# Layer 2 of a four-layer graph network: two kinds of blocks interleaved chunk by chunk, sums four chunks behind

### Which function is being tuned?

```python
def _L2_gnn_ref(x, edge_index, W_key, b_key, W_query, b_query, W_value, b_value, W_skip, b_skip):
    k = x @ W_key + b_key
    q = x @ W_query + b_query
    v = x @ W_value + b_value
    src, dst = edge_index[0], edge_index[1]
    gate = jax.nn.sigmoid(k[dst] + q[src])
    msg = gate * v[src]
    agg = jax.ops.segment_sum(msg, dst, num_segments=N_NODES)
    return agg + x @ W_skip + b_skip
```

### What does the change do?

Layer 2 now takes a kept and the following fresh block as one pair of 14 steps, kept chunks on even steps and fresh ones on odd steps; the 25th kept block stands alone at the end. One-hots get 14 buffers, `gated` and `halves` seven each. `add_up` comes four steps after `meet`. The one-hots of a fresh chunk are made three to four steps before its `meet`. POOL makes the f16 remainders of fresh chunks alone; those of kept chunks are made on DVE (`second_half`). A kept block sums into one PSUM bank and a fresh one into another, and one DVE reduction per block (`keep`) takes the place of one ACT copy and two DVE additions.

```diff
+MIX = 2 * NC
+LAG = 4
-        hots_c = [carve(73.5 + 5.25 * c, HOTS, bf16) for c in range(NC)]
+        hots_c = [carve(kb, HOTS, bf16) for kb in [73.5 + 5.25 * i for i in range(9)] + [24.5, 29.75, 49, 54.25, 59.5]]
-        gated = [carve(122.5 + 3.5 * i, CH * D) for i in range(3)]
-        halves = [carve(124.25 + 3.5 * i, 2 * CH * D, f16) for i in range(3)]
+        gated = [carve(122.5 + 1.75 * i, CH * D) for i in range(NC)]
+        halves = [carve(134.75 + 1.75 * i, 2 * CH * D, f16) for i in range(NC)]
+        def kind_of(j, s):
+            if last_pair(j):
+                return "slots", s
+            return ("natural" if s % 2 else "slots"), s // 2
+        def hot_of(j, s):
+            kind, c = kind_of(j, s)
+            return 2 * c + (kind == "natural")
 # SyncE: loads
-                        if not isinstance(n, int) or n > 0:
-                            sp.wait_ge(agg_made if kept else pre_made, n * NC + (PLACES + c + 1 - NC))
+                    if not isinstance(j, int) or j > 0:
+                        sp.wait_ge(agg_made, j * MIX + (PLACES + to + 1 - MIX))
 # POOL
+                def body(j, r, first=False):
+                    for s in steps_of(j):
+                        if kind_of(j, s)[0] == "natural":
+                            to = halves[s % NC]
+                            pool.wait_ge(msg_hi, mixed_at(j, s))
+                            pool.tensor_tensor(to[:, n:2 * n], gated[s % NC], to[:, 0:n], ALU.subtract).then_inc(rest_made, 1)
 # PE
+                def body(j, r, first=False):
+                    for s in steps_of(j):
+                        meet(j, r, s)
+                        if s >= LAG or not first:
+                            add_up(*before_that(j, r, s, LAG))
 # DVE
+                def second_half(j, r, s):
+                    n = CH * w_
+                    to = halves[s % NC]
+                    dve.wait_ge(msg_hi, mixed_at(j, s))
+                    V.tensor_tensor(to[:, n:2 * n], gated[s % NC], to[:, 0:n], ALU.subtract).then_inc(msg_lo, 1)
+                def keep(j, kind):
...
+                    V.tensor_reduce(to[:, 0:w_], PS[:, bank:bank + 2 * w_].rearrange("p (s f) -> p f s", s=2), AX.X, ALU.add)\
+                        .then_inc(kept, 1)
+                def body(j, r, first=False):
+                    for s in steps_of(j):
+                        gate(j, r, s)
+                        if s == 2 and not first:
+                            keep(j - 1, "slots")
+                        if s == 3 and not first:
+                            keep(j - 1, "natural")
+                        if s >= 2 or not first:
+                            j2, r2, s2 = before_that(j, r, s, 2)
+                            if kind_of(j2, s2)[0] == "slots":
+                                second_half(j2, r2, s2)
+                        if kind_of(j, s)[0] == "natural":
+                            select_ahead(select_rows, j, s + 4)
+                        elif not last_pair(j):
+                            select_ahead(select_sums, j, s + 3)
```

More of the change, by code:

```diff
@@ L425, in build @@
         q_in = added[4:6]
+        fresh_in = hots_put
+        rest_made = relu_made
         block = ctx.enter_context(nc.Block())
@@ L511, in blocks, with mixed_pairs, last_pair, mixed_at @@
                 body(i * 2, 0)
+        def mixed_pairs(eng, body):
+            for j in range(3):
+                body(j, 2 * j % 3, first=j == 0)
+            with eng.Fori(1, PAIRS_N // 3 - 1) as i:
+                for t in range(3):
+                    body(i * 3 + t, 2 * t % 3)
+            for j in range(PAIRS_N - 3, PAIRS_N + 1):
+                body(j, 2 * j % 3)
+        def last_pair(j):
+            return isinstance(j, int) and j == PAIRS_N
+        def kind_of(j, s):
[5 more added lines that the diff above has]
+            return 2 * c + (kind == "natural")
+        def mixed_at(j, s):
+            return j * MIX + (s + 1)
+        def before_that(j, r, s, back):
+            return (j, r, s - back) if s >= back else (j - 1, (r + 1) % 3, MIX + s - back)
+        def steps_of(j):
+            return range(NC if last_pair(j) else MIX)
+        def wait_rest(eng, j, s):
+            kind, c = kind_of(j, s)
+            if kind == "slots":
+                eng.wait_ge(msg_lo, j * NC + (PLACES + c + 1))
+            else:
+                eng.wait_ge(rest_made, j * NC + (PAIRS_N * NCH + c + 1))
         def place(j, q):
@@ L671, in slots @@
                 sp.wait_ge(splits_lo, 2 * NC * (m + 1))
-                def load(j, kept, between=True):
-                    n = j * 2 + (0 if kept else 1)
-                    for c in range(NC):
-                        if not isinstance(n, int) or n > 0:
-                            sp.wait_ge(agg_made if kept else pre_made, n * NC + (PLACES + c + 1 - NC))
[L679 to L686, removed]
@@ L688, in store, with load @@
-                def store(j, kept):
-                    sp.wait_ge(zb_kept, j * 2 + (NS + (1 if kept else 2)))
-                    sp.nop(nofuse=True)
-                    sp.dma_start(acc[k][bass.ds(j * P + (0 if kept else NS * P), P), :], ystage[:, 0:w_]).then_inc(y_stored, 16)
+                def load(j, s):
+                    kind, c = kind_of(j, s)
+                    to = hot_of(j, s)
+                    if not isinstance(j, int) or j > 0:
+                        sp.wait_ge(agg_made, j * MIX + (PLACES + to + 1 - MIX))
+                        sp.nop(nofuse=True)
+                    if kind == "slots":
+                        sp.dma_start(hots_c[to], hots[bass.ds(j, 1), c, :, :].rearrange("a p n -> p (a n)")).then_inc(slot_in[c], 16)
+                    else:
+                        rows = slot_rows[bass.ds(j + NS, 1), c * PAIR:(c + 1) * PAIR, :]
+                        sp.dma_start(sel_c[to], rows.rearrange("a k s -> a (k s)").to_broadcast((P, PAIR * P))).then_inc(fresh_in[c], 16)
@@ new lines, in store @@
+                def store(j):
+                    sp.wait_ge(zb_kept, j + (NS + 1))
+                    sp.nop(nofuse=True)
+                    sp.dma_start(acc[k][bass.ds(j * P, P), :], ystage[:, 0:w_]).then_inc(y_stored, 16)
+                    if not last_pair(j):
+                        sp.wait_ge(nat_kept, j + (PAIRS_N + 1))
+                        sp.nop(nofuse=True)
+                        sp.dma_start(acc[k][bass.ds(j * P + NS * P, P), :], ystage_n[:, 0:w_]).then_inc(y_stored, 16)
@@ L693, in load_slots, with load_mixed @@
+                def load_mixed(j, first=False):
+                    for s in steps_of(j):
+                        load(j, s)
+                        if s == 2 and not first:
+                            store(j - 2)
                 def load_slots(j, c):
@@ L748, in slots @@
                 else:
[L749 to L756, removed]
+                    load_mixed(0, True)
+                    load_mixed(1, True)
+                    with sp.Fori(2, PAIRS_N) as j:
+                        load_mixed(j)
+                    load_mixed(PAIRS_N)
+                    store(PAIRS_N - 1)
+                    store(PAIRS_N)
                 sp.wait_ge(y_stored, 16 * NB * (m + 1))
@@ L864, in last_parts @@
                 n = CH * W_TAB[5]
[L866 to L871, removed]
+                def body(j, r, first=False):
[4 more added lines that the diff above has]
+                            pool.tensor_tensor(to[:, n:2 * n], gated[s % NC], to[:, 0:n], ALU.subtract).then_inc(rest_made, 1)
+                mixed_pairs(pool, body)
             pool.memset(identb[:, :], 0.0).then_inc(const_ready, 1)
@@ L1440, in slots, with meet @@
                 pe.wait_ge(splits_lo, 2 * NC * (m + 1))
[L1442 to L1446, removed]
+                def meet(j, r, s):
+                    kind, c = kind_of(j, s)
+                    at = (s + r) % 3 * 1024
+                    if kind == "slots":
+                        pe.wait_ge(slot_in[c], j * 16 + (32 * NS + 16))
                         of = j * (2 * w_)
@@ L1450, in meet @@
                         of = j * (2 * w_) + NS * 2 * w_
[L1451 to L1464, removed]
@@ L1465, in meet @@
-                    last.then_inc(pre_made, 1)
[L1467 to L1479, removed]
-                    last.then_inc(agg_made, 1)
@@ L1482, in body @@
[L1482 to L1491, removed]
+                    if not isinstance(j, int) or j > 0 or s >= 3:
+                        pe.wait_ge(pre_free, j * MIX + (NS * NC + s + 1 - 3))
@@ new lines, in meet @@
+                    n = hot_of(j, s)
+                    for b in range(CH):
+                        cut = slice(b * P, (b + 1) * P)
+                        to = at + b * P
+                        for h in range(2):
+                            last = nc.tensor.matmul(PS[:, to:to + P], selS[n][:, cut],
+                                                    qsplit[:, ((c * CH + b) * 2 + h) * H:((c * CH + b) * 2 + h + 1) * H],
```

(106 more changed lines are left out.)

### What did one profiled run look like?

How to read it: one execution, slowest core, us unless ns; L and a number is a source line. 1 busy time by engine, 2 the same in 40 slices (tenths; PEclk the granted TensorE clock), 3 DMA queues, 4 the chain that set the end, 5 groups by cost and what they waited for, 6 DMA issues and landing times. The chain is left out here.

```text
span 4469.6 us, 125703 instructions
## 1 busy us (share of the span) xinstructions
PE 3559.2 (80%) x48222; PEld 3259.9 (73%) x48222; DVE 2585.3 (58%) x3516; ACT 1713.9 (38%) x2778; POOL 2440.3 (55%) x2291
## 2 busy tenths in 40 slices
PE   0666759999699999769999899889757777777396
PEld 0555558888699999758888788778647667677396
DVE  5989968888411110246666666666346666666502
ACT  0555659999400000133333333333224444444200
POOL 0182777777666666547777777777104444444100
PEclk9877779999899999979999999999879999999698
DMA  4644359888999999579888888889517677677596
GB/s 140 251 184 173 143 206 327 325 326 323 288 403 364 418 418 417 220 247 301 295 294 277 276 298 294 284 284 299 189 49 271 225 245 251 234 247 249 165 407 245
DMA packets 437225, 1212.62 MB, mean 271 GB/s; under 512 B 111451, under 2 KB 250698, under 8 KB 429863
## 3 DMA queue, kind: packets, MB, share of 16 engines
q1 hardware_dynamic: 331478, 919.45, 57.8%
q10 hardware_dynamic: 39406, 174.14, 9.8%
q0 software_dynamic: 66016, 114.12, 8.7%
HBM read 844.59 MB, written 364.93 MB: 271 GB/s over the span
## 5 line engine op out<-in xcount | busy, mean ns | idle before, releaser
L946 POOL DMA_INDIRECT feat_slot<-SK,sidx_p x900 | 1079.0, 1199 | 515.2 <-issue 372.4
L988 POOL DMA_INDIRECT arena<-tab_l_src,SK x864 | 901.3, 1043 | 366.7 <-issue 264.5
L870 POOL TENSOR_TENSOR arena<-arena 128x448 f16<-128x448 f32 x343 | 363.0, 1058 | 651.8 <-ACT arena L1771 651.7
L1291 PE MATMUL PS<-arena 128*128 128x192 bf16 (+1 forms) x7203 | 615.7, 248 | 107.0 <-DVE arena L2252 77.9
L1291 PEld LDWEIGHTS PS<-arena 128*128 128x128 bf16 x7203 | 606.8, 98 | 114.4 <-DVE arena L2252 62.3
L1458 PE MATMUL PS<-arena 128*128 128x128 f16 x4802 | 460.4, 223 | 136.3 <-DVE arena L2433 75.8
L1390 PE MATMUL PS<-arena 128*128 (+1 forms) x4178 | 420.7, 224 | 33.4 <-DVE arena L2467 33.3
L1462 PE MATMUL PS<-arena 128*128 (+1 forms) x4802 | 439.7, 195 | 0.6 <-issue 0.6
L1458 PEld LDWEIGHTS PS<-arena 128*128 128x128 bf16 x4802 | 313.2, 99 | 164.0 <-issue 149.8
L1764 ACT ACTIVATE arena<-PS,scale_i 128x448 f32<-128x448 f32 x343 | 217.7, 635 | 437.3 <-PE PS L1462 433.8
L1462 PEld LDWEIGHTS PS<-arena 128*128 128x128 bf16 x4802 | 378.6, 100 | 0.8
(11 more groups left out here) (299 smaller groups left out, 6395.5 us busy)
## 6 DMA issues: line engine op xcount, KB each, us to landing
arena<-slot_rows SPq DMA_DIRECT2D x343, 448.0 KB
arena<-cnt_t SPq DMA_DIRECT2D x147, 896.0 KB, 10.2
hots<-arena ACTq DMA_DIRECT2D x175, 672.0 KB
arena<-hots SPq DMA_DIRECT2D x175, 672.0 KB
arena<-cnt_t SPq DMA_DIRECT2D x147, 672.0 KB, 8.4
cnt_t<-arena SPq DMA_DIRECT2D x49, 1568.0 KB
cnt_s<-arena SPq DMA_DIRECT2D x49, 1568.0 KB
arena<-in_edge_attr_dram ACTq DMA_DIRECT2D x55, 937.5 KB
```

What stands on the lines that cost most here:

```text
L870: pool.tensor_tensor(halves[i][:, n:2 * n], gated[i], halves[i][:, 0:n], ALU.subtract).then_inc(msg_lo, 1)
L946: pool.indirect_dma_start(feat_slot, bass.IndirectOffsetOnAxis(ap=sidx_p[odd][:, n:n + 1].bitcast(u32), axis=0), fwin[h][:, t * D:(t + 1) ...
L988: pool.indirect_dma_start(qgot[n % 3][:, slot_of[t] * P:(slot_of[t] + 1) * P], None, tab_src[4], bass.IndirectOffsetOnAxis(ap=gidx[odd][:, ...
L1291: last = nc.tensor.matmul(PS[:, at:at + w3], ring[u % RING][:, of:of + P], esplit[:, (i * CH + w) * w3:(i * CH + w + 1) * w3], start=u == ...
```

### How long did it take before?

| what | value |
|---|---|
| profiled execution | 4471.22 us, span 4469.6 us |
| layer 2, first to last POOL remainder | 3354.3 to 4167.6 us, about 814 us, 24.5 pairs of blocks |
| PE busy in these 814 us | 625.35 us |
| DVE busy | 531.75 us |
| ACT busy | 384.52 us |
| POOL busy | 362.35 us |
| granted TensorE clock there | 0.97 to 0.98 of full speed |
| DMA share there, by stretches of about 100 us | 0.68 to 0.76 |

### What was expected?

DVE (26.1 us a pair), PE (26.0) and DMA (25.4) bound layer 2; about 10 per cent for waits gives 28.7 us. 24.5 x (33.2 - 28.7) saves 110 us: 4415 us, 8 in 10 between 4365 and 4465.

### What happened to the run time?

The kernel now needs 3.8% less time.

The changed kernel takes 4337.55 us (median of 4 runs, 4310.3 to 4355.42) against 4506.41 us (4484.75 to 4527.38) for the kernel before in the same comparison. The ratio is 0.962, with a 95% interval of 0.954 to 0.9701: faster, by 169 us, where 110 was forecast (off the 4524.56 us that were known then). Layer 2, from the first sigmoid to the last, took 814.1 us before and takes 649.6 now (3357.0 to 4006.6 us), so the whole gain lies there.

The account below looks back on a forecast made before the run.

Parts of the forecast that it names:

- the mechanism: Layer 2: interleaving averages DVE-bound fresh and chain-bound kept blocks; later sums, more buffers and earlier one-hots take waits off PE.
- one term of the sum: Layer 2: a pair of blocks goes from 33.2 to 28.7 us, 24.5 times, saving 110 us.
- both waits: Layer 2, PE: sums waiting for the POOL remainder in kept blocks, and PE waiting for DVE's one-hots in fresh blocks.
- The floor: Layer 2, DVE's work for a pair: 23.1 less 2.0, plus about 0.7 and 4.3, giving 26.1 us.
- the margin: Layer 2: three resources need 25 to 26 us each, none hides completely; about 10 per cent for waits gives 28.7 us.
- the starting figure: Layer 2 before: a pair takes 33.2 us (18.94 fresh, 14.27 kept), with DVE's work 23.1 us (16.45 + 6.67).
- The other terms: DVE per pair: less 2.0 us for additions, plus about 0.7 for two reductions, plus 4.3 for seven remainders.
- The f16 remainder on DVE: Kept chunks in layer 2: seven remainders a pair on DVE, each like the gate's 617 ns, 4.3 us.
- the row comparison: DVE in layer 2: 1171 ns, may shorten a little, as POOL runs beside it half as often.
- The rival that did not come: Layer 2: late loads stall DVE in one in-order queue; step 2.5 us, pair 35 us, about 4570 us; slower 0.05.

### Why the prediction had the direction right and the size wrong

The forecast was 4415 us, 110 us below the 4524.56 us that were known of the kernel before, with a range down to 4365; the kernel took 4337.55 us, 169 us below the 4506.41 of the same comparison. The direction and the mechanism held; one term of the sum, the time of a pair of blocks (one kept and one fresh, seven chunks each), was too long.

**Main cause of the gain.** A step of layer 2 (one chunk) had two bounds of its own before. In fresh blocks it was the one-hots, which DVE makes: seven steps took 17.5 us. In kept blocks it was the chain sigmoid, gate, f16 copy, f16 remainder on POOL, which the sums two chunks later had to wait for: 2.03 us a step. The waits of PE in the kernel before, 3400 to 4160 us, show both (total, times, longest); L1478 are the sums, L1458 the first matmul of a chunk, L2433 the last of its one-hots:

```profile
PE PS L1478 <- POOL arena L870: 72.2, 212, 1.1
PE PS L1458 <- DVE arena L2433: 70.5, 129, 1.5
```

The remainders on POOL in the kernel before show the pace: a fresh block from 3698.47 (the last of a kept block) to 3715.94, a kept one from there to 3730.21.

```profile
3698.47 1.11 POOL L870 TENSOR_TENSOR arena<-arena 128x448 f16<-128x448 f32 x1 [1.19 <-ACT arena L1771]
3701.59 1.03 POOL L870 TENSOR_TENSOR arena<-arena 128x448 f16<-128x448 f32 x1 [2.01 <-ACT arena L1771]
...
3715.94 1.03 POOL L870 TENSOR_TENSOR arena<-arena 128x448 f16<-128x448 f32 x1 [1.09 <-ACT arena L1771]
3717.96 1.04 POOL L870 TENSOR_TENSOR arena<-arena 128x448 f16<-128x448 f32 x1 [0.98 <-ACT arena L1771]
...
3730.21 1.31 POOL L870 TENSOR_TENSOR arena<-arena 128x448 f16<-128x448 f32 x1 [0.98 <-ACT arena L1771]
3733.53 1.03 POOL L870 TENSOR_TENSOR arena<-arena 128x448 f16<-128x448 f32 x1 [2.01 <-ACT arena L1771]
```

Interleaving spreads the first bound over both kinds of steps, the longer lag removes the second, and the gain needs both. With all remainders on POOL, the longer lag without interleaving brought layer 2 from 814.1 us to 780.1; interleaving with sums two steps behind (and a finished block reduced early enough not to hold them) brought it to 742.6; both together brought it to 644.5. Apart they give 34 and 71.5 us, together 169.6: 64 more than the sum of the two. Each alone leaves the other bound: with the lag alone kept steps fell to 1.58 us while a fresh block took 18.9 us at full clock; with interleaving alone every step took 2.07 us, and the sums waited 107.4 us for the remainder. With both, a step takes 1.72 us in the changed kernel where nothing disturbs it. The prediction named both waits and said that both would go; in the changed kernel PE's matmuls wait for no POOL remainder, and 6.7 us for one-hots.

The runs with whole blocks have the later sums, the larger buffers and the earlier loads as well, so those parts are not what makes the rest of the gain; they were not tried one by one. One part goes with interleaving and was not tried alone either: a fresh chunk's one-hots are made three to four steps ahead, and only two ahead in the runs with whole blocks. DVE was busy for 15.69 of the 18.90 us of such a fresh block. As an estimate, a longer lead there could bring at most the 3.2 us that are left, 77 us for 24 blocks, of the 136 us between 780.1 and 644.5.

**The step that failed.** The prediction summed DVE's work for a pair to 26.1 us, took that as a floor, and then said "none can hide completely: I add about 10 per cent for waits and get 28.7 us a pair". Over the layer a pair took 649.6 / 24.5 = 26.5 us, pauses of the loop included, and 24.0 us where nothing disturbs it. The floor was too high by the 2.2 us that the pair was missed by, and the reason for the margin did not hold:

- The floor. In the undisturbed three pairs (3862.52 to 3934.64 us) DVE's busy time was 71.72 / 3 = 23.9 us a pair, not 26.1. About 1.2 us of the excess came in with the starting figure: the prediction took a pair for 33.2 us with DVE busy for 23.1, from windows that began before the pair; the pair that repeats takes 31.94 us, with DVE busy for 21.89 (33.2 us is right only as the layer's average with its pauses, 814.1 / 24.5). Another 1.2 us came from adding whole durations. The durations of a pair on DVE in the three pairs add up to 26.7 us: 14 gates of 0.608, seven comparisons each of 0.675 and 0.613, seven remainders of 1.186, two reductions of 0.278 and one copy of 0.344. Their busy time is 23.9 us, because the records of back-to-back instructions overlap by some 75 ns, as two neighbours in the timeline at the end show (3998.37 + 1.49 = 3999.86, and the next begins at 3999.78). In a pair of the kernel before 19 of 32 neighbours overlapped so, by 1.5 us in all; in the three pairs of the changed kernel 107 of 112, by 2.75 us a pair. The other terms nearly cancel, as told below. The Trainium skill ("Perfetto Trace Analysis", section "Summary: the profiler window per engine type") says that DVE's window in the profile runs through the write acknowledgement. The overlap of 75 ns fits such a window; no run here separates the acknowledgement from the rest.
- The margin. In the undisturbed three pairs DVE was busy 99% and PE 96% at once. With PE up to three PSUM areas ahead, the one-hots three to four steps ahead and the sums four behind, two engines near full load hardly waited for each other. No margin was due there. That the layer as a whole still took 26.5 us, close to 23.9 and the margin of 2.6, is luck: most of the difference is pauses of the loop, told below, which the prediction had not named.

**Two errors that cancelled.** The f16 remainder on DVE was priced like the gate at 617 ns and measured 1203; the row comparison, the first of the two that make a one-hot, was priced at 1171 ns (the prediction said that it "may shorten a little") and measured 675. Per pair that is +4.1 and -3.5 us, and that they cancelled is luck. Both are one effect: which DVE instruction begins behind a POOL remainder. With blocks interleaved, moving half of the remainders to DVE bought nothing: with all of them on POOL the kernel took 4313.44 us, ratio 0.9614 (0.9534 to 0.9694). With blocks whole, the same split was worth 36 us of layer 2 (780.1 against 744.3).

**The rival that did not come.** The prediction's way to a slower kernel was late loads stalling DVE. DMA was indeed at 0.95 share and 332 GB/s in the undisturbed pairs, but the row comparison waited 8.6 us for slot rows in all of layer 2.

**What still stands between 24.0 and 26.5 us.** The chain of work that ended last, in the changed kernel from 3400 to 3980 us, has five long pieces (start, us, what):

```profile
3506.69 3.92 issue
3591.68 4.55 issue
3677.27 3.98 issue
3760.63 4.00 issue
3844.80 3.18 issue
```

They are 83 to 86 us apart, once for every three pairs, which is the body of the loop. At the one near 3760 PE had finished its matmuls at 3758.33, ran two at 3764.63, and was back at work at 3767.92: 9.6 us. From 3765 to 3770 its granted clock was 0.50, the lower of the two levels. On the starts of POOL's remainders the five pauses cost about 50 us, 2.0 us a pair. The kernel before has seven such pauses, of 4.28 to 7.90 us on its chain and 93 to 101 us apart, which cost about 43 us in the same measure. So they are no part of the change's gain. What fills them was not tried.

### What carries over to other kernels?

When two kinds of work alternate in long stretches, and each is held by something else (here a busy engine in one, a chain's latency in the other), interleaving and deeper buffering belong together: tried alone, each meets the other's bound and looks poor. Price the merged loop by the busy time of the fullest engine in the merged order rather than by added durations with a margin, where the hand-overs have slack (here sums four steps behind, one-hots three to four ahead; with sums two behind, PE waited 107.4 us). Take the busy time of what repeats from one instruction to the same one of the next repeat, not from a window set by eye. And before moving work between DVE and POOL, look at the shortest and the longest time of their instructions: if the spread is wide, the move may only change which one pays for the collision.

### What did the runs show of the hardware?

A DVE instruction can take more than twice as long when it begins behind one of POOL, while the gate isn't touched at all. The timeline of the changed kernel at the last POOL remainder of layer 2 (start, us, engine, operation):

```profile
3997.83 0.62 DVE L2461 TENSOR_TENSOR arena<-arena,PS 128x448 f32<-128x448 f32 x1 [0.96 <-ACT arena L1826]
...
3998.34 1.04 POOL L929 TENSOR_TENSOR arena<-arena 128x448 f16<-128x448 f32 x1 [1.67 <-ACT arena L1834]
...
3998.37 1.49 DVE L2468 TENSOR_TENSOR arena<-arena 128x448 f16<-128x448 f32 x1
...
3999.78 0.61 DVE L2461 TENSOR_TENSOR arena<-arena,PS 128x448 f32<-128x448 f32 x1
```

The DVE remainder begins 0.03 us after POOL's and takes 1.49 us; with POOL idle the same instruction takes 616 ns, its minimum. Shortest, median and longest time in layer 2, of the row comparison before (L2380) and after (L2435), the remainder on DVE after (L2468) and the gate before (L2397):

```profile
L2380 DVE TENSOR_SCALAR arena<-arena,pnum x168: 671/1136/1492, 3362.4 to 4148.0; 128x1792 bf16<-128x1792 bf16 x168
L2435 DVE TENSOR_SCALAR arena<-arena,pnum x168: 669/674/686, 3357.3 to 3991.3; 128x1792 bf16<-128x1792 bf16 x168
L2468 DVE TENSOR_TENSOR arena<-arena x175: 616/1158/1497, 3364.9 to 4008.9; 128x448 f16<-128x448 f32 x175
L2397 DVE TENSOR_TENSOR arena<-arena,PS x343: 603/621/623, 3352.1 to 4166.1; 128x448 f32<-128x448 f32 x172
```

After the change the row comparison's place in the order no longer put it behind a POOL remainder: 151 of 168 met none, and the other 17 began at least 0.56 us before it. With all remainders on POOL it took up to 1496 ns again. How long it waits depends on when it begins. Before the change, one that began 0.03 us behind a POOL remainder (3701.59) took 1.49 us and one that began 0.39 us behind (3711.18) took 1.14, against 0.67 alone:

```profile
3701.62 1.49 DVE L2380 TENSOR_SCALAR arena<-arena,pnum 128x1792 bf16<-128x1792 bf16 x1
3711.57 1.14 DVE L2380 TENSOR_SCALAR arena<-arena,pnum 128x1792 bf16<-128x1792 bf16 x1
```

By these times both were held until about 0.85 us after POOL's start. The gate, one of whose two inputs lies in PSUM, stayed within 603 to 623 ns in the kernels before and after, though 316 of 343 ran beside a POOL remainder before. POOL's own remainder has a median of 1034 and 1037 ns in these two. The Trainium skill states the rule ("SBUF — State Buffer", section "Who interferes with whom"): DVE and GpSimd (POOL) share a port pair that only one of them holds at a time, and the other waits; DVE instructions with two inputs in SBUF need it, as do copies, casts and instructions with a scalar operand in the two-port modes, and an instruction with at most one SBUF input outside those modes doesn't. The trace agrees on the remainder (two SBUF inputs), the row comparison (a scalar operand; its mode is in no row here) and the gate, with the numbers above.
